# Mamba-2 blocks on 8 cores: B and C in one 32-column tile, C moved by a DMA, x projected in tiles of 32 tokens

## The chip, the cores and the metric

The kernel runs on the 8 cores of one Trainium2 chip, four cores for each of two images. The metric is the device time of one execution in microseconds, on the slowest core; lower is better. Engines are named as the profile does: PE is TensorE (PEld its weight loads), DVE is VectorE, ACT is ScalarE, POOL is GpSimd, SP is SyncE, which here issues DMAs only.

## What is computed

A 64x64 grid of tokens with 64 channels goes through four stages, each on the group-normed sum so far. Stage 0 is a small graph attention, stage 1 a selective scan, and stages 2 and 3 are two rounds each of a Mamba-2 block over columns and one over rows. That makes eight blocks, and the change touches only them. Cut to what matters, a block is:

```python
zxbcdt = x @ Win                      # x: sequences of 64 tokens, 64 channels, rms-normed
z   = zxbcdt[..., :128]
xBC = silu(causal_conv(zxbcdt[..., 128:288], Wconv, bconv))
xh, Bm, Cm = x part (8 heads of 16), B part (16), C part (16)
dt  = softplus(zxbcdt[..., -8:] + dt_bias)
cum = cumsum(dt * -exp(A_log))
scores = einsum("bln,bsn->bls", Cm, Bm)[..., None] * decay(cum) * dt
y = einsum("blsh,bshp->blhp", scores, xh)   # and the same on the reversed sequence
y = rmsnorm((y + D * xh) * silu(z), gn_w) @ Wout
```

## The kernel before

A `call` is one block; there are eight, c = 0 to 7. A core holds half of a sequence's positions in each half of its partitions (NB = 2), so a call has 32 units of two sequences of 64 tokens; eight units are a *group*. Calls 0 to 6 have four groups, the last call has one, since a core then needs only its own rows.

**Front of a call.** The tokens are normed, dt and the decays are computed, split in three bf16 parts, written to DRAM (`keep_decays`, from the queues of SP and POOL) and loaded again in the layout of the decay matmuls (`decay_rows`, `decay_cols`, SP's queue). Beside that, PE projects z, and x, B and C of group 0.

**The loop.** Every engine then runs its own copy of a loop over `tau` from -9 to about 35; I call one value a *step*. What an engine does in a step is written by hand: `every(tau, 8, offset, groups)` gives the group whose turn comes at `8 g + offset`. Between the engines only semaphores count. In a step PE issues the log matmul of unit tau+2 (`decay_logs`), the distance matmul of unit tau+3 (both line 842), and the output `y` of unit tau-1 (line 887). Of one unit, the absolute value of the distances is taken by ACT (line 1227) or, for three units in eight, by DVE (1873); the log matmul waits for it. ACT then takes the exponential (1219 or 1223), DVE (1845) or POOL (1364) multiplies it by the scores, and y waits for that. Three banks of PSUM serve the units in turn.

Around this skeleton stands what the change touches. PE is an in-order engine in its matmuls, and each of the following has its step.

- `rows_of_x(g)`, on SP: four DMAs (lines 507, 508) lay the conv taps of a group's x in `XS[g % 2]`.
- `project_bc(g)`, on PE at 8g-7 (line 822): B and C of the two halves b are four column tiles of 32, 512 tokens each; B fills 16 of its 32 columns, C 16 of its own. It waits for `gm_ready` of the group before, since bank 6 holds that group's scores until then.
- `tanh_bc(g)`, on ACT at 8g-5 (1202 tanh, 1204 bias); `gate_b`, `gate_c` on DVE at 8g-4 (1768, 1771), 64 partitions x 512 each. C2 gets its rows from partitions 64 up, so B and C then lie on the same partitions.
- `scores(g)`, on PE at 8g-3 (833), 16 matmuls into bank 6; `scale_scores(g)`, on DVE at 8g-2 (1779).
- `project_x(k, half)`, on PE: k counts half groups, at 4k-6 and 4k-5 (808, two column tiles of 64 tokens; half 0 begins with a bias matmul over the bank, 803). ACT takes its tanh at 4k-4 (1196), DVE gates at 4k-3 (1752, two operations).
- `sum_squares(g)` (905) at 8g+14 waits for DVE's `join_squares` (1825); `project_out(g)` (917) at 8g+16; `scale_out(g)` (1799, four operations) at 8g+17 on DVE. ACT loads a table at steps 14, 16, 22, 24 and 28.
- `y_turned`: four DMAs on SP (538), first wanted by POOL at unit 20.

The matmuls of f32 operands show two records each in the trace.

## Time and profile before

| | |
|---|---|
| median of 3 runs | 1192.53 us (1192.21 to 1192.69) |
| the profiled execution | 1192.41 us |
| its span, slowest core (all: 1183.7 to 1190.6) | 1190.6 us |
| PE busy | 913.6 us, 77% |
| DVE busy | 873.1 us, 73% |
| ACT busy | 748.9 us, 63% |
| POOL busy | 599.5 us, 50% |
| granted PE clock, mean of the slowest core | 0.934 |

The eight calls take from about 384 us to the end. The busy shares are means over four stages of different kinds. Below, starts are in us from the start of the span, durations in us unless "mean ns" is said, and a square bracket after a row tells how long the engine had been idle before it and who ended that.

### The profile page before, as it was taken

The page shows a single profiled execution, that of the slowest core. Times are in us where ns is not written, and L with a number is a line of the kernel's source. Part 1 is how long each engine was busy: PE and PEld are TensorE (multiplying, and loading weights), DVE is VectorE, ACT ScalarE, POOL GpSimd, SP SyncE. Part 2 cuts the span into 40 slices and gives each one's busy share as a digit, 9 for nine tenths or more (in the row PEclk, how much of TensorE's full clock was granted, in tenths as well). Part 3 has the DMA queues.
Part 4 walks back from the last instruction along what each step waited for, and adds up shares of the span by engine and source line. Part 5 has one row for each costly group of instructions (what it writes and reads, how often), then busy time and mean ns, then how long its engine had stood idle before and what let it go on. Part 6 is the DMA issues. An engine that isn't in the chain of part 4 may idle for free.

```text
span 1190.6 us, 26851 instructions; the slowest of 8 cores (1183.7 to 1190.6 us)
## 1 busy us (share of the span) xinstructions
PE 913.6 (77%) x10758; PEld 448.7 (38%) x10758; DVE 873.1 (73%) x1396; ACT 748.9 (63%) x1279; POOL 599.5 (50%) x496
## 2 busy tenths in 40 slices
PE   2526777777655798799889878986998799799866
PEld 2212222222112354454435544543544354344434
DVE  3454999999994688667667866766686678767764
ACT  1027777878635577576756757674767567576744
POOL 0002787888771276257417734650574276246612
PEclk9998888888876999999999999997999999999997
DMA  7004555555535340151034014101510340142010
GB/s 248 0 1 57 67 71 66 66 63 66 67 47 176 69 89 4 46 109 31 2 79 99 9 45 97 44 2 47 108 31 2 90 89 7 45 89 53 2 30 20
DMA packets 115244, 69.48 MB, mean 58 GB/s; under 512 B 90096, under 2 KB 95888, under 8 KB 114096
## 3 DMA queue, kind: packets, MB, share of 16 engines
q1 hardware_dynamic: 111568, 64.85, 28.2%
q0 software_dynamic: 3552, 2.92, 1.0%
q8 instruction: 85, 1.39, 0.5%
q14 instruction: 39, 0.32, 0.1%
HBM read 22.85 MB, written 4.54 MB: 23 GB/s over the span
## 4 chain that ended last, share of the span: by engine, by line
PE 35%; DVE 19%; ACT 14%; issue 13%; POOL 12%; DMA 4%; SPq 2%; POOLq 0%; ACTq 0%; DVEq 0%
POOL Z L1318 10%; PE bank L842 7%; PE bank L808 6%; PE bank L887 4%; PE bank L905 2%; PE bank L822 2%; DMA block_weights<-callw 2%; DVE bank L1873 2%; ACT bank L1227 2%; DVE XP L1694 2%; ACT L1229 2%; DVE O L1825 1%; ACT SQ L1196 1%; PE bank L917 1%; PE bank L928 1%
## 5 line engine op out<-in xcount | busy, mean ns | idle before, releaser
L1358 POOL TENSOR_TENSOR SQ<-SQ,folded_weights 128x512 f32<-128x512 f32 x79 | 100.3, 1270 | 142.0 <-DVE SQ L1845 142.0
L1616 DVE TENSOR_TENSOR_SCAN Z<-SS,bank 128x512 f32<-128x512 f32 x128 | 154.8, 1210 | 0.0
L1318 POOL TENSOR_TENSOR Z<-Z,folded_weights 128x512 f32<-128x512 f32 x96 | 127.2, 1332 | 48.4 <-DVE Z L1616 48.4
L808 PE MATMUL bank<-folded_weights,work 128*64 128x128 f32 x1856 | 126.4, 280 | 0.0
L1119 ACT ACTIVATE SS<-extra,small 128x504 f32<-128x504 f32 x128 | 90.1, 712 | 51.8 <-DVE Z L1616 48.4
L1364 POOL TENSOR_TENSOR SQ<-O,SQ 128x512 f32<-128x512 f32 x86 | 109.3, 1274 | 19.5 <-ACT O L1223 18.8
L887 PE MATMUL bank<-SQ,work 128*32 128x64 f32 x3712 | 109.9, 224 | 0.0
L316 POOL DMA_DIRECT2D decays_kept<-extra x48 | 32.0, 671 | 152.6 <-ACT extra L1175 134.2
L808 PEld LDWEIGHTS bank<-folded_weights,work 128*64 128x64 f32 x1856 | 100.2, 138 | 21.0 <-issue 17.2
L1752 DVE SCALAR_TENSOR_TENSOR work<-SQ,bank 64x512 f32<-64x512 f32 x116 | 79.5, 685 | 30.1 <-ACT SQ L1196 28.6
L1219 ACT ACTIVATE bank<-bank 128x512 f32<-128x512 f32 x95 | 55.4, 583 | 69.1 <-PE bank L842 69.0
L690 PE MATMUL bank<-SS,channel_groups 128*128 128x512 f32 x128 | 78.4, 701 | 20.8 <-DVE Z L1616 18.6
L842 PE MATMUL bank<-SS,work 128*128 128x512 bf16 x232 | 89.4, 385 | 6.0 <-DMA SS<-decays_kept 5.9
L887 PEld LDWEIGHTS bank<-SQ,work 128*32 128x32 f32 x3712 | 74.7, 111 | 50.2 <-issue 44.3
L1227 ACT ACTIVATE bank<-bank 128x512 f32<-128x512 f32 x145 | 85.6, 590 | 9.6 <-PE bank L842 9.6
L1607 DVE TENSOR_TENSOR bank<-Y,bank 128x512 f32<-128x512 f32 x128 | 86.9, 679 | 1.1 <-PE bank L690 1.0
L1223 ACT ACTIVATE O<-bank 128x512 f32<-128x512 f32 x86 | 51.4, 598 | 54.2 <-PE bank L842 54.2
L1873 DVE TENSOR_TENSOR bank<-bank,constants 128x512 f32<-128x512 f32 x87 | 60.7, 698 | 32.4 <-PE bank L842 31.0
L1845 DVE TENSOR_TENSOR SQ<-bank,SQ 128x512 f32<-128x512 f32 x95 | 65.3, 687 | 22.6 <-PE bank L887 13.8
L1364 POOL TENSOR_TENSOR SQ<-SQ 128x512 f32<-128x512 f32 x51 | 64.9, 1272 | 28.8 <-ACT SQ L1223 18.8
L822 PE MATMUL bank<-work,folded_weights 128*32 128x512 f32 x464 | 60.8, 642 | 20.3 <-DMA work<-XP 20.3
L1761 DVE SCALAR_TENSOR_TENSOR Z<-bank,Z 128x512 f32<-128x512 f32 x58 | 40.1, 692 | 37.4 <-ACT bank L1240 36.3
(291 smaller groups left out, 2047.0 us busy)
## 6 DMA issues: line engine op xcount, KB each, us to landing
work<-XP SPq DMA_DIRECT2D x116, 134.0 KB, 2.4
extra<-SQ SPq DMA_DIRECT2D x32, 256.0 KB, 5.1
extra<-work SPq DMA_DIRECT2D x32, 256.0 KB, 5.0
Y<-Y SPq DMA_DIRECT2D x28, 256.0 KB, 4.2
block_weights<-callw SPq DMA_DIRECT2D x8, 735.0 KB, 5.0
decays_kept<-extra POOLq DMA_DIRECT2D x42, 64.0 KB, 3.0
work<-decays_kept SPq DMA_DIRECT2D x88, 24.0 KB
SS<-dec_rhs SPq DMA_DIRECT2D x2, 1024.0 KB, 6.5
```

The source lines that it names most:

```text
L808: last = mm(bank[3][64 * b:64 * b + 64, 128 * j:128 * j + 128], XS[(k // 2) % 2][b][:, PADL * q + at:PADL * q + at + L], w, start=False, s ...
L822: last = mm(bank[6][32 * j:32 * j + 32, :], wbc[t][:, 32 * j:32 * j + 32], src, start=(t == 0), stop=(t == 1), tile_position=(0, 32 * j), ...
L842: return mm(bank[u % 3], LHS[k][r][:, 2 * a:2 * a + 128], cols, start=(k == 0), stop=(k == 1), skip_group_check=True)
L887: last = mm(bank[4 + k % 2][32 * h4:32 * h4 + 32, a:a + 64], xs[:, 32 * h:32 * h + 32], by[:, 64 * h:64 * h + 64], start=first_ or skip_in ...
L1119: A(dA[te % 3][:, :, 1:L], dt_wide[te // 2 % 4].rearrange("p (s l) -> p s l", l=L)[:, :, 1:L], ACT.Exp, scale=negA[:, te % S1:te % S1 + 1] ...
L1227: A(bank[u % 3], bank[u % 3], ACT.Abs).then_inc(sg("abs_by_act"), 1)
L1318: g.tensor_tensor(hc[t_ % 11], hs[t_ % 4], c_rep[k % 2][t_ % 2], ALU.mult).then_inc(sg("s1_hc"), 1)
L1358: g.tensor_tensor(MM[u % 3], MM[u % 3], Dhalf, ALU.add).then_inc(sg("mixed"), 1)
L1364: product = g.tensor_tensor(MM[u % 3].rearrange("p (h l) -> p h l", l=L), DK[u % 3].rearrange("p (h l) -> p h l", l=L), GM[(u // 8) % 2][: ...
L1607: v.tensor_tensor(weighed(t_), b_rep[(t_ // S1) % 2][t_ % 2], bank[U_BANKS[t_ // 2 % 3]], ALU.mult).then_inc(sg("s1_dbu"), 1)
L1616: v.tensor_tensor_scan(hs[t_ % 4], decay1[t_ % 3], weighed(t_), 0.0, ALU.mult, ALU.add).then_inc(sg("s1_h"), 1)
L1873: v.tensor_tensor(grid(bank[u % 3]), grid(bank[u % 3]), C("toward").unsqueeze(1).broadcast_to([128, 8, L]), ALU.mult).then_inc(sg("abs_by_ ...
```

## The change

B and C of one batch half now share a column tile of 32 (B in 0 to 15, C in 16 to 31), and the four tiles are the two batch halves times the two halves of the group's eight positions, 256 tokens each. Weights and folded weights shrink from 128 to 32 columns. ACT's and DVE's operations run over 128 partitions x 256, the gate in one instead of two. B is then read where it lies, while C lies 16 partitions above it; a DMA copies `BC[16:128]` to `C2[0:112]`. Group 0's copy is issued from POOL's queue behind the decay stores, the others from SP's. BC and C2 have two buffers. The scores come in two parts of eight matmuls, and PE waits between them for its own first part.

The steps move: `project_bc` from 8g-7 to 8g-9, `tanh_bc` from 8g-5 to 8g-8, the gate from 8g-4 to 8g-7. `rows_of_x(g+1)` is issued before `rows_of_c(g)`. `project_x` uses four tiles of 32 tokens, twice as many matmuls of the same 128 columns. Some semaphores of the softplus are joined into one, with the same waits.

```diff
-            wbc = [FW[:, 256 + 128 * t:384 + 128 * t] for t in range(2)]
+            wbc = [FW[:, 256 + 32 * t:288 + 32 * t] for t in range(2)]
...
+                def rows_of_c(g):
+
+                    sp.wait_ge(sg("bc_ready"), c * NGROUP + g + 1)
+                    sp.dma_start(C2[g % 2][0:112, :], BC[g % 2][16:128, :]).then_inc(sg("c_rows"), 16)
...
                     rows_of_decay(1)
+                    rows_of_x(2)
+                    rows_of_c(1)
...
                 for g in range(2, groups):
-                    rows_of_x(g)
                     rows_of_decay(g)
+                    if g + 1 < groups:
+                        rows_of_x(g + 1)
+                    rows_of_c(g)
...
-                            for b in range(NB):
-                                last = mm(bank[3][64 * b:64 * b + 64, 128 * j:128 * j + 128],
-                                          XS[(k // 2) % 2][b][:, PADL * q + at:PADL * q + at + L], w, start=False,
-                                          stop=(at == 1), tile_position=(0, 64 * b), skip_group_check=True)
+                            for part in range(4):
+                                b, first = part // 2, PADL * q + at + 32 * (part % 2)
+                                last = mm(bank[3][32 * part:32 * part + 32, 128 * j:128 * j + 128],
+                                          XS[(k // 2) % 2][b][:, first:first + 32], w, start=False,
+                                          stop=(at == 1), tile_position=(0, 32 * part), skip_group_check=True)
...
-                            src = XS[g % 2][j % 2].rearrange("p (q l) -> p q l", l=PADL)[:, :, at:at + L]
-                            last = mm(bank[6][32 * j:32 * j + 32, :], wbc[t][:, 32 * j:32 * j + 32], src,
+                            part, b = divmod(j, NB)
+                            src = XS[g % 2][b].rearrange("p (q l) -> p q l", l=PADL)[:, 4 * part:4 * part + 4, at:at + L]
+                            last = mm(bank[6][32 * j:32 * j + 32, 0:QW], wbc[t], src,
...
                     pe.wait_ge(sg("bc_ready"), c * NGROUP + g + 1)
-                    for u in range(8):
-                        for b in range(NB):
...
+                    if g == 0:
+                        pe.wait_ge(sg("first_c_rows"), (c + 1) * 16)
+                    else:
+                        pe.wait_ge(sg("c_rows"), (c * (NGROUP - 1) + g) * 16)
+                    for part in range(2):
+                        if part == 1:
+                            pe.wait_ge(sg("scored"), 2 * (c * NGROUP + g) + 1)
+                        for u in range(4):
...
-                    g = every(tau, 8, -7, groups)
+                    g = every(tau, 8, -9, groups)
                     if g is not None and g > 0:
                         project_bc(g)
...
-                    g = every(tau, 8, -5, groups)
+                    g = every(tau, 8, -8, groups)
                     if g is not None and g > 0:
                         tanh_bc(g)
...
+                pool.wait_ge(sg("bc_ready"), c * NGROUP + 1)
+                pool.dma_start(C2[0][0:112, :], BC[0][16:128, :]).then_inc(sg("first_c_rows"), 16)
...
-                    for offset, work_ in ((-4, gate_bc), (-2, scale_scores)):
+                    for offset, work_ in ((-7, gate_bc), (-2, scale_scores)):
```

On PE, the second call, steps -1 to 1. Before, line 808 is a half of x, 887 is y, 822 is the B/C projection:

```order
L842 MATMUL bank1<-Z,work 128x512 [waits abs_by_act]
L842 MATMUL bank2<-SS,work 128x512
L808 MATMUL bank3<-folded_weights1,work 64x128 x8
L842 MATMUL bank2<-Z,work 128x512 [waits abs_by_dve]
L842 MATMUL bank0<-SS,work 128x512 [waits multiplied]
L842 MATMUL bank0<-Z,work 128x512 [waits abs_by_dve]
L842 MATMUL bank1<-SS,work 128x512 [waits multiplied]
L887 MATMUL bank4<-SQ,work 32x64 [waits mixed,x_ready,z_copied]
L887 MATMUL bank4<-SQ,work 32x64 x7
L822 MATMUL bank6<-work,folded_weights1 32x512 [waits gm_ready,x_rows1]
L822 MATMUL bank6<-work,folded_weights1 32x512 x7
```

After, the same steps, with these lines now numbered 861 (842), 818 (808), 906 (887) and 833 (822):

```order
L861 MATMUL bank1<-Z,work 128x512 [waits abs_by_act]
L861 MATMUL bank2<-SS,work 128x512
L833 MATMUL bank6<-work,folded_weights1 32x256 [waits gm_ready,x_rows1]
L833 MATMUL bank6<-work,folded_weights1 32x256 x7
L818 MATMUL bank3<-folded_weights1,work 32x128 x16
L861 MATMUL bank2<-Z,work 128x512 [waits abs_by_dve]
L861 MATMUL bank0<-SS,work 128x512 [waits multiplied]
L861 MATMUL bank0<-Z,work 128x512 [waits abs_by_dve]
L861 MATMUL bank1<-SS,work 128x512 [waits multiplied]
L906 MATMUL bank4<-SQ,work 32x64 [waits mixed,x_ready,z_copied]
L906 MATMUL bank4<-SQ,work 32x64 x7
```

The projection has moved from behind the first y to ahead of the half of x in step -1. It moves in the same way from step 9 to 7 and from 17 to 15.

On ACT, the second call, steps -1 to 2. Before, line 1196 is the tanh of x, 1202 and 1204 are tanh and bias of B and C:

```order
L1219 ACTIVATE bank0<-bank0 128x512 [waits decay_logs]
L1223 ACTIVATE O<-bank1 128x512 [waits mixed,decay_logs]
L1196 ACTIVATE SQ<-bank3 128x512 [waits x_ready,x_projected]
L1223 ACTIVATE O<-bank2 128x512 [waits mixed,decay_logs]
L1227 ACTIVATE bank0<-bank0 128x512 [waits distances]
L1223 ACTIVATE SQ<-bank0 128x512 [waits mixed,decay_logs]
L1227 ACTIVATE bank1<-bank1 128x512 [waits distances]
L1240 ACTIVATE bank7<-Z 128x512 [waits z_ready,z_copied]
L1219 ACTIVATE bank1<-bank1 128x512 [waits decay_logs]
L1202 ACTIVATE SQ<-bank6,small 128x512 [waits bc_ready,bc_projected]
L1204 ACTIVATE bank6<-bank6,block_weights1 128x512 [waits bc_tanh]
```

After, the pair (now 1221 and 1223) stands behind the tanh of x (1215), ahead of the next exponential (1242) and absolute value (1246):

```order
L1238 ACTIVATE bank0<-bank0 128x512 [waits decay_logs]
L1242 ACTIVATE O<-bank1 128x512 [waits mixed,decay_logs]
L1215 ACTIVATE SQ<-bank3 128x512 [waits x_ready,x_projected]
L1221 ACTIVATE SQ<-bank6,small 128x256 [waits bc_ready,bc_projected]
L1223 ACTIVATE bank6<-bank6,block_weights1 128x256 [waits bc_tanh]
L1242 ACTIVATE O<-bank2 128x512 [waits mixed,decay_logs]
L1246 ACTIVATE bank0<-bank0 128x512 [waits distances]
```

It has moved three steps earlier, from step 3 to step 0; so do its twins, from 11 to 8 and from 19 to 16.

## Rows read from the trace of the kernel before

**Rows 1.** The page: part 1, and one group of its part 5

```profile
PE 913.6 (77%) x10758; PEld 448.7 (38%) x10758; DVE 873.1 (73%) x1396; ACT 748.9 (63%) x1279; POOL 599.5 (50%) x496
...
L887 PE MATMUL bank<-SQ,work 128*32 128x64 f32 x3712 | 109.9, 224 | 0.0
```

**Rows 2.** Chain of waits, front of the second call: start, us, what

```profile
507.19 3.09 DMA decays_kept<-extra
...
514.71 2.27 DMA work<-decays_kept
```

**Rows 3.** Timeline of PE and ACT, second call, step 12: start, us, engine, line

```profile
545.35 0.39 PE L842 MATMUL bank<-Z,extra 128*128 128x512 bf16 x1
...
545.78 0.60 ACT L1223 ACTIVATE O<-bank 128x512 f32<-128x512 f32 x1 [0.28 <-PE bank L842]
546.27 0.59 ACT L1227 ACTIVATE bank<-bank 128x512 f32<-128x512 f32 x1
...
546.92 0.39 PE L842 MATMUL bank<-Z,extra 128*128 128x512 bf16 x1 [0.38 <-ACT bank L1227]
```

**Rows 4.** Timeline, second call, steps 16 to 20, ACT, DVE and PE

```profile
555.51 0.60 ACT L1223 ACTIVATE SQ<-bank 128x512 f32<-128x512 f32 x1 [0.31 <-PE bank L842]
...
558.05 1.39 DVE L1752 SCALAR_TENSOR_TENSOR work<-SQ,bank 64x512 f32<-64x512 f32 x2 [1.62 <-ACT SQ L1196]
...
565.25 0.39 PE L842 MATMUL bank<-Z,work 128*128 128x512 bf16 x1 [0.36 <-DVE bank L1873]
```

**Rows 5.** Timeline of PE, second call, steps -1, 6 to 9 and 13

```profile
519.52 1.09 PE L808 MATMUL bank<-folded_weights,work 128*64 128x128 f32 x16
...
533.08 0.43 PE L887 MATMUL bank<-SQ,work 128*32 128x64 f32 x16
533.44 0.38 PE L803 MATMUL bank<-folded_weights 32*128 32x512 bf16 x1
533.75 1.09 PE L808 MATMUL bank<-folded_weights,work 128*64 128x128 f32 x16
534.78 0.39 PE L842 MATMUL bank<-Z,extra 128*128 128x512 bf16 x1
...
538.86 0.43 PE L887 MATMUL bank<-SQ,work 128*32 128x64 f32 x16
539.11 1.92 PE L822 MATMUL bank<-work,folded_weights 128*32 128x512 f32 x16
540.96 0.39 PE L842 MATMUL bank<-Z,extra 128*128 128x512 bf16 x1
...
547.81 1.15 PE L833 MATMUL bank<-extra,work 32*64 32x64 f32 x32
548.92 0.39 PE L842 MATMUL bank<-Z,work 128*128 128x512 bf16 x1
```

**Rows 6.** Timeline of ACT, second call, steps 8 and 9

```profile
537.85 0.59 ACT L1196 ACTIVATE SQ<-bank 128x512 f32<-128x512 f32 x1
538.76 0.60 ACT L1223 ACTIVATE O<-bank 128x512 f32<-128x512 f32 x1 [0.31 <-PE bank L842]
```

**Rows 7.** Groups by line, 480 to 1190 us: busy us, mean ns, idle before

```profile
L1202 ACT ACTIVATE SQ<-bank,small 128x512 f32<-128x512 f32 x25 | 17.1, 683 | 0.1
...
L1768 DVE SCALAR_TENSOR_TENSOR work<-SQ,bank 64x512 f32<-64x512 f32 x25 | 16.8, 670 | 15.9 <-ACT bank L1204 15.9
...
L1275 ACT ACTIVATE O<-bank,constants 128x256 f32<-128x256 f32 x16 | 7.6, 473 | 10.1 <-PE bank L928 10.1
...
L1687 DVE TENSOR_TENSOR O<-bank,O 128x256 f32<-128x256 f32 (+1 forms) x7 | 3.0, 423 | 16.7 <-ACT O L1166 16.7
```

**Rows 8.** DMA issues: SP in the second call's front; the page's part 6

```profile
517.00 0.60 SPq L508 DMA_DIRECT2D work<-XP  x1
...
work<-XP SPq DMA_DIRECT2D x116, 134.0 KB, 2.4
...
decays_kept<-extra POOLq DMA_DIRECT2D x42, 64.0 KB, 3.0
```

More of the change, by code:

```diff
@@ L207, in program @@
         XS = [[work[:, 2048 + SEQS * (2 * i + b):2048 + SEQS * (2 * i + b + 1)] for b in range(2)] for i in range(2)]
-        BB = work[:, 4192:4704]
+        BC = [work[:, 4192 + 256 * i:4448 + 256 * i] for i in range(2)]
         LHS = [[t.bitcast(BF16) for t in (work[:, 5216:5728], work[:, 5728:6240])],
@@ L214, in program @@
                  for i, name in enumerate(NAMES)}
-        C2 = extra[:, 2304:2816]
-        TX, TBC = SQ[:, 0:512], SQ[:, 512:1024]
+        C2 = [extra[:, 2304 + 256 * i:2560 + 256 * i] for i in range(2)]
+        TX, TBC = SQ[:, 0:512], SQ[:, 512:768]
         GM = [SQ[:, 1024 + 512 * i:1536 + 512 * i] for i in range(2)]
@@ L829, in scores @@
                     pe.wait_ge(sg("bc_ready"), c * NGROUP + g + 1)
-                    for u in range(8):
-                        for b in range(NB):
-                            h, a = slice(32 * b, 32 * b + 32), slice(64 * u, 64 * u + 64)
-                            last = mm(bank[6][64 * b:64 * b + 64, a], BB[h, a], C2[h, a], start=True, stop=True,
-                                      tile_position=(32 * b, 64 * b), skip_group_check=True)
-                    last.then_inc(sg("scored"), 1)
+                    if g == 0:
[6 more added lines that the diff above has]
+                        for u in range(4):
+                            for b in range(NB):
+                                j, a = NB * part + b, slice(64 * u, 64 * u + 64)
+                                h, to = slice(32 * j, 32 * j + 16), 256 * part + 64 * u
+                                last = mm(bank[6][64 * b:64 * b + 64, to:to + 64], BC[g % 2][h, a], C2[g % 2][h, a],
+                                          start=True, stop=True, tile_position=(32 * j, 64 * b), skip_group_check=True)
+                        last.then_inc(sg("scored"), 1)
                 def decay_matmul(u, k):
@@ L1010, in softplus_exp @@
                 act.wait_ge(sg(prefix + "_added"), base + 1)
-                A(e, v, ACT.Abs, bias=bias).then_inc(sg(prefix + "_abs"), 1)
-                act.wait_ge(sg(prefix + "_abs"), base + 1)
-                A(e, e, ACT.Exp, scale=-1.0).then_inc(sg(prefix + "_e"), 1)
-                act.wait_ge(sg(prefix + "_e"), base + 1)
-                A(r, e, ACT.Ln, bias=two).then_inc(sg(prefix + "_log"), 1)
-                act.wait_ge(sg(prefix + "_log"), base + 1)
+                A(e, v, ACT.Abs, bias=bias).then_inc(sg(prefix + "_exp"), 1)
+                act.wait_ge(sg(prefix + "_exp"), 4 * base + 1)
+                A(e, e, ACT.Exp, scale=-1.0).then_inc(sg(prefix + "_exp"), 1)
+                act.wait_ge(sg(prefix + "_exp"), 4 * base + 2)
+                A(r, e, ACT.Ln, bias=two).then_inc(sg(prefix + "_exp"), 1)
+                act.wait_ge(sg(prefix + "_exp"), 4 * base + 3)
                 A(r, r, ACT.Exp, scale=-1.0).then_inc(sg(prefix + "_exp"), 1)
@@ L1865, in call @@
                         scale_out(g)
-                    for offset, work_ in ((-4, gate_bc), (-2, scale_scores)):
+                    for offset, work_ in ((-7, gate_bc), (-2, scale_scores)):
                         g = every(tau, 8, offset, groups)
-                        if g is not None and (g > 0 or offset != -4):
+                        if g is not None and (g > 0 or offset != -7):
                             work_(g)
@@ L2048, in _block @@
     g["cxa"], g["cxb"] = pair(3, 2, taps[:, 0:128]), pair(1, 0, taps[:, 0:128])
[L2049 to L2055 removed]
+    g["cbca"], g["cbcb"] = pair(3, 2, taps[:, 128:160]), pair(1, 0, taps[:, 128:160])
+    g["wbc"] = np.concatenate([Win[:, 256:288]] * 2)
     g["bx"] = np.broadcast_to(bconv[0:128], (32, 128))
[L2058 to L2060 removed]
+    g["bbc"] = np.tile(bconv[128:160], 4)
     for hd in range(2):
```

38 lines of the change are left out of this document (11 added, 27 removed).

## Prediction, made before the change was run

> **What bounds the kernel now.** I read the page's busy shares first: TensorE leads with 77% [rows 1], so a cut of its work looks like time won. The share is a mean over stages, though. Only the eight calls are touched; seven have four groups, the last has one. I followed one call, the second, in the chain of waits and in the timeline of each engine, and the same gaps return in the fifth. Three regimes follow one another in a call.
>
> Its *front*, up to the first `decay_logs`, hangs on DMAs: the last parts of the decays are written out by 510.3, SyncE then issues the loads, and the last load lands at 517.0 [rows 2]. TensorE has nothing better to do until then.
>
> The *first half* (steps -2 to 13 of the loop over `tau`) is mostly TensorE back to back. But a step also has a floor: distance, absolute value, log. ScalarE exponentiates from 545.78 and takes the absolute value from 546.27 (0.59), and only then TensorE starts the next step at 546.92; this step had begun at 545.35, so the floor is 1.57 us [rows 3]. A step with less TensorE work than that gets no shorter.
>
> The *second half* (14 to 29) runs from TensorE into ScalarE and then VectorE: step 16's exponential starts 0.31 after ScalarE was ready for it, the table load and a tanh follow, VectorE has idled 1.62 before its gate at 558.05, and TensorE waits for VectorE at 565.25 [rows 4]. From 558.05 to there VectorE is the bound.
>
> **The change part by part.** The profiled execution took 1192.41 us, of which its span is 1190.6 and 1.8 lies around it, 0.1 below the median of 1192.53, so the sum is made against 1192.41.
>
> *B and C projected at half width.* One projection of a group is 16 records of 512 columns, 539.11 to 540.96: 1.85 [rows 5]. Four tiles share the array, so a record costs about 0.107. Half the columns give 0.053 each, 0.85 for the 16. The old places are steps 1, 9 and 17; the new ones are -1, 7 and 15, directly ahead of an x half of the same tile shape. An insertion costs 0.85 + 0.03 = 0.88.
>
> The three insertions all land on steps that TensorE bounds: step 7, for one, has today its x half at 533.75 and the next step's first matmul right behind it at 534.78 [rows 5], and behind step 15 ScalarE is the one that waits, 0.31 [rows 4]. So +2.64 per call.
>
> The removals are worth less. In step 9, with the projection gone, TensorE needs only 0.9 us and the floor decides. ScalarE now has the tanh and the bias of B and C directly behind its x tanh of 537.85, at 538.34. With a bias 512 columns take ScalarE 0.68 and 256 take 0.47 [rows 7], so 0.47 for the tanh, 0.03 of handover, 0.36 until the bias lets the next one start: 539.20. The exponential that started at 538.76 [rows 6] is late by 0.44; the absolute value starts 0.49 behind it, takes 0.59 [rows 3] and ends at 540.29, and TensorE goes on at 540.34 where it went on at 540.96 [rows 5]. That is 0.62 won, not 1.85. Step 1 is built alike: -1.24 for the two. In step 17 nothing is won, as VectorE is the bound until 565.25 and TensorE already waited 0.36 for it [rows 4].
>
> *VectorE.* Two gates of 64 partitions (0.67 each) become one of 128x256, 0.42 by an operation of that size [rows 7]. In steps 4 and 12 the old ones lay beside TensorE's work. In the third group the new one stands at step 17, in the stretch that VectorE bounds: +0.42; the old pair (1.36) leaves step 20, but the x gate behind it then waits for ScalarE's x tanh, which the 0.42 has also delayed. I take zero net, with -0.9 and +0.4 as ends.
>
> *x in tiles of 32 tokens.* A half is 16 records at two tiles now, 32 records at four tiles after. Today's takes 1.03 (533.75 to 534.78), 0.85 of it streaming. The y matmuls are the nearest rows with four tiles: 16 records of 64 columns in 0.25, at most 0.016 each, with as many weight loads; twice the columns gives 0.027, and 32 of them 0.85 again. So the streaming is equal. What changes is the switch of tile shape: from y to the bias matmul it is 0.36, from y to the B/C projection, the same shape, 0.25. That is 0.11 less for a half that follows y or the projection directly, and 0.03 less at its end: -0.14. A half with the bias ahead keeps the first switch: -0.03 [rows 5]. Six halves of the first kind and four of the second lie on the bound: -0.96. The Trainium skill, "TensorEngine Tiling (Array Packing)", Key Properties, says that a new tiling mode drains the engine and a new tile does not; the 0.11 above agrees.
>
> *Scores in two parts.* 32 records take 1.11 (547.81 to 548.92) [rows 5]. Between the parts TensorE now waits for its own last record: a record lasts 0.22 from start to end where the next could start after 0.03, [rows 1], and a handover from engine to engine is some 0.06 (546.86 to 546.92) [rows 3]. No row shows such a wait. Bounds are 0.1 and 0.5; I take 0.3, the record's length plus a handover. It counts in steps 5 and 13 (in the latter y, the gate and the joined squares follow it): +0.6. In step 21 VectorE still has its work; at the front the decays cover it.
>
> *The C rows.* At the front the Pool queue sends them after the last decay store. The last store has landed at 510.3; a Pool DMA issued only then, at 3.0 to land, is there at 513.3, before the 517.0 of the decays, so nothing is lost; without that cover a late row would cost up to 1 us per call [rows 2, 8]. Within a call SyncE sends them a full four steps before the scores, which covers 0.6 of issue and 2.4 of landing [rows 8]. Ahead of them SyncE now has group 2's x rows, and behind them the four Y transfers, which nobody wants before unit 20.
>
> *x rows of group 1.* The projection at step -1 wants them two steps earlier. The last is issued at 517.00 and lands 2.4 later, 519.4 [rows 8]; TensorE gets there about 519.5, where today's x half starts [rows 5]. By the same count the other calls wait 0 to 0.5: +0.2.
>
> *Front work.* ScalarE's tanh and bias of group 0 shrink by 0.4, TensorE's projection by 0.9; both lie under the decay loads [rows 2]: zero.
>
> Per call: 2.64 - 1.24 - 0.96 + 0.6 + 0.2 = +1.24. Seven calls: +8.7. The last call, one group, pays the wait in its scores: +0.3. Sum 1192.41 + 9.0 = **1201.4**.
>
> **Rivals.** *TensorE's work counts in full.* If the removed projections had each kept the next step waiting, the three would give 0.86 each, 2.58, the halves 0.96, against 0.8 for waits: -2.74 per call, 1173. For it speaks that the next matmul does follow today's projection without a gap, at 540.96 [rows 5]. Against it stand the floor and step 17. Weaker forms of it lie between 1173 and 1190.
>
> *Half way.* If either ScalarE's detour in steps 1 and 9 is hidden (each then falls to the floor, another -0.45), or step 15's insertion is covered (-0.88), the sum is +0.35 per call: 1195; with both it is -0.53, 1189. So this case is centred within 0.2% of before.
>
> *The x halves get dearer.* They have twice the matmuls and weight loads. If a record is paced not by columns but as in the score matmuls, (1.11 - 0.14)/32 = 0.030 [rows 5], a half costs +0.12, ten of them 1.2, and if the switch saves nothing another 0.96: 3.4 per call, 1216. It decides as soon as a record takes more than 0.027. The Trainium skill, "TensorE: Matmul & The Clock Gate", Part 3, The mechanism, says that a weight load overlaps running matmuls only if its row group differs, and all these tiles use every row. By that rule the loads would be exposed. The y rows, with a load for every record inside 0.016, speak against it [rows 5].
>
> *The C rows come late* and the change is a wait: scores would stand on a DMA in the trace. Four steps of lead make this unlikely; it costs some us and is part of the slow side.
>
> **How the numbers follow.** The first, 1201.4, has its own range of 1196 to 1207 (self-wait 0.1 to 0.5, insertions 0.75 to 1.0) and a chance of 0.50. Half way, 1189 to 1196: 0.17, of which 0.15 is within 0.2%. Dearer x or late rows, 1207 to 1218: 0.17. TensorE in full, 1173 to 1189: 0.16. A range of 1188 to 1212 holds the first two, two thirds of the third, and the edge of the last: about 0.8. A measurement of this kernel can tell some 0.2% (2.4 us) from no change. Faster 0.18, same 0.15, slower 0.67.
>
> **What would show it.** In the trace after: B/C projections of 0.85 to 0.9 at steps -1, 7 and 15, with no gap behind them; steps 1 and 9 of about 2.0 us instead of 2.6, with ScalarE's exponential late behind the bias; an x half of 0.9 without and 1.0 with the bias; a hole of 0.25 to 0.4 between the two parts of the scores; the group of steps 14 to 21 longer by about 0.75. I am wrong if steps 1 and 9 shrink to 1.6, if step 15's insertion leaves VectorE's gate where it was, if an x half exceeds 1.1, or if TensorE waits for C rows.

## The result, and the profile after

The changed kernel takes **1213.6 us** (median; 1211.9 to 1218.3), the kernel before 1192.4 beside it: 1.019 times as long, interval 1.015 to 1.023. The direction was forecast, the size (+9, it was +21) was not, and 1213.6 lies just above the range of 1188 to 1212. Now and then an execution runs in a slower state, with one half of the cores at a lower granted clock; the times, ratios and intervals below are of the other executions.

Page of the kernel after, part 1 (as in [rows 1]): busy time, share, instructions.

```profile
PE 903.8 (75%) x12614; PEld 460.9 (38%) x12614; DVE 842.1 (70%) x1367; ACT 736.2 (61%) x1279; POOL 608.0 (50%) x504
```

TensorE is busy 10 us less than before and VectorE 31 less, yet the span of the slowest core is 19 us longer (1209.5 against 1190.6). Busy time doesn't tell where the time went; steps do. I took the start of each step's first decay matmul from the TensorE timelines of all eight cores and seven full calls (56 of each step). Here are the mean lengths in us where they differ; the other steps agree within 0.03, but for 22 with 4.66 and 4.49, and 28 with 3.08 and 3.14.

```
step      -1     1     2     3     5     7     9    11    13    14    15    17    19    21    23   sum of -2..28
before  1.56  2.64  2.24  2.15  2.00  2.15  2.63  2.15  2.00  4.03  2.14  2.62  2.78  2.00  2.20   70.1
after   3.91  2.01  2.93  2.09  2.26  2.86  2.01  2.00  2.26  3.19  2.85  2.12  3.32  2.55  2.00   73.0
```

3.0 us per call, seven calls: 21, on the mean of the cores. The fronts between the calls are equal within 0.2 us. Most of the small terms are where the forecast put them. Timeline of PE, kernel after, second call of core 1, step 7, and the scores of step 13 (to be held against [rows 5]):

```profile
542.48 1.05 PE L833 MATMUL bank<-work,folded_weights 128*32 128x256 f32 x16
543.35 1.06 PE L818 MATMUL bank<-folded_weights,work 128*32 128x128 f32 x32
544.33 0.39 PE L861 MATMUL bank<-Z,extra 128*128 128x512 bf16 x1
...
554.44 1.43 PE L852 MATMUL bank<-extra,work 16*64 16x64 f32 x32
555.80 0.39 PE L861 MATMUL bank<-Z,work 128*128 128x512 bf16 x1
```

The projection takes 0.87 (543.35 - 542.48), the x half behind it 0.98 (32 records), where the 16 records of before took 1.03; the scores take 1.36 instead of 1.11. ACT in the same call, steps 8 and 9 (as [rows 6]):

```profile
545.25 0.59 ACT L1215 ACTIVATE SQ<-bank 128x512 f32<-128x512 f32 x1
545.73 0.48 ACT L1221 ACTIVATE SQ<-bank,small 128x256 f32<-128x256 f32 x1
546.24 0.45 ACT L1223 ACTIVATE bank<-bank,block_weights 128x256 f32<-128x256 f32 x1
546.61 0.59 ACT L1242 ACTIVATE O<-bank 128x512 f32<-128x512 f32 x1
```

The exponential stands behind the tanh and the bias of B and C, as forecast, and the step lasts 2.01. What wasn't forecast is at steps -1 to 2 of the same call:

```profile
522.64 0.38 PE L861 MATMUL bank<-SS,work 128*128 128x512 bf16 x1
524.40 1.07 PE L833 MATMUL bank<-work,folded_weights 128*32 128x256 f32 x16 [1.38 <-DMA work<-XP]
525.29 1.05 PE L818 MATMUL bank<-folded_weights,work 128*32 128x128 f32 x32
...
527.67 0.39 PE L861 MATMUL bank<-Z,work 128*128 128x512 bf16 x1 [0.79 <-DVE bank L1886]
...
529.69 0.60 PE L861 MATMUL bank<-Z,work 128*128 128x512 bf16 x1 [1.05 <-ACT bank L1246]
...
531.77 1.72 PE L818 MATMUL bank<-folded_weights,work 128*32 128x128 f32 x32
```

TensorE waits 1.38 for group 1's x rows. Then come the idle 0.79 and 1.05 of steps 0 and 1, and from 529.69 every matmul is slow: 0.60 for a record of 0.39, 1.72 for the x half of 1.08. The chain of waits of that call names the transfer: issued at 520.67, landed 3.68 later.

```profile
520.05 0.58 SPq L507
520.63 0.04 issue
520.67 3.68 DMA work<-XP
```

Windows of the same core and call: PE, PEld, DVE, ACT and POOL busy, granted clock, DMA share.

```profile
526.00:528.00 2.00, 1.21 (x18) 0.30 (x8) 0.88 (x2) 1.30 (x3) 0.56 (x1) 1.00 0.31 66
528.00:530.00 2.00, 0.95 (x19) 0.40 (x18) 1.96 (x4) 1.97 (x6) 1.43 (x2) 0.93 0.92 214
530.00:532.00 2.00, 2.00 (x26) 0.73 (x28) 1.03 (x4) 1.92 (x5) 1.03 (x2) 0.50 0.60 133
532.00:534.00 2.00, 2.00 (x38) 1.29 (x32) 0.65 (x1) 0.15 (x1) 1.92 (x2) 0.72 1.20 194
```

The clock is at 0.50 of full speed, 1.2 GHz instead of 2.4, behind the idle stretch. In 27 of the 56 calls step 2 is over 0.6 longer than its median of 2.23, and in these the granted clock over the first 2.23 us of the step is 0.50 to 0.67; in the other 29 it is 1.00. Before, step 2 is long in none. The idle times ahead of it are nearly the same in both kinds of call (0.79, then 1.05 and 1.03 on the mean), so what decides between them is not seen here.

### The profile page after: what moved, and what is told of

Same layout as the page of the kernel before. It is cut to its first block, busy times and chain, and to the rows that moved or that the text cites. A ratio compares the mean times of both kernels' runs of the same rounds, so it can differ in the third digit from the quotient of the medians.

```text
span 1209.5 us, 30585 instructions; the slowest of 8 cores (1198.8 to 1209.5 us)
## 1 busy us (share of the span) xinstructions
PE 903.8 (75%) x12614; PEld 460.9 (38%) x12614; DVE 842.1 (70%) x1367; ACT 736.2 (61%) x1279; POOL 608.0 (50%) x504
## 3 DMA queue, kind: packets, MB, share of 16 engines
q8 instruction: 99, 1.62, 0.6%
## 4 chain that ended last, share of the span: by engine, by line
PE 34%; DVE 17%; issue 14%; ACT 13%; POOL 11%; DMA 6%; SPq 4%; ACTq 0%; POOLq 0%; DVEq 0%
POOL Z L1337 10%; PE bank L818 6%; PE bank L861 6%; PE bank L906 4%; PE bank L924 2%; DMA work<-XP 2%; PE bank L852 2%; ACT bank L1246 2%; DVE XP L1715 2%; DMA decays_kept<-extra 2%; DMA block_weights<-callw 2%; SPq L332 2%; PE bank L833 2%; ACT SQ L1215 2%; ACT L1248 1%
## 5 line engine op out<-in xcount | busy, mean ns | idle before, releaser
L818 PE MATMUL bank<-folded_weights,work 128*32 128x128 f32 x3712 | 141.0, 302 | 0.0
L818 PEld LDWEIGHTS bank<-folded_weights,work 128*32 128x32 f32 x3712 | 112.2, 122 | 22.6 <-issue 16.9
L861 PE MATMUL bank<-Z,work 128*128 128x512 bf16 x120 | 48.5, 405 | 38.2 <-ACT bank L1246 22.2
L861 PE MATMUL bank<-Z,extra 128*128 128x512 bf16 x112 | 43.9, 392 | 29.7 <-ACT bank L1246 18.4
```

Source lines behind the costliest of these rows:

```text
L818: last = mm(bank[3][32 * part:32 * part + 32, 128 * j:128 * j + 128], XS[(k // 2) % 2][b][:, first:first + 32], w, start=False, stop=(at = ...
L861: return mm(bank[u % 3], LHS[k][r][:, 2 * a:2 * a + 128], cols, start=(k == 0), stop=(k == 1), skip_group_check=True)
```

## Experiments

Ratios are against the kernel before on the same chip, with their intervals; steps are means over 8 cores and 7 calls, as above.

### The late rows and the clock

**early_x1.** The x rows of group 1 leave SyncE's queue first.

```
 rows_of_x(0)
+if groups > 1:
+    rows_of_x(1)
 keep_decays(sp, "M", c)
...
 if groups > 1:
-    rows_of_x(1)
     rows_of_decay(1)
```

> The changed kernel, but SyncE issues the x rows of group 1 right behind those of group 0, ahead of all decay stores and loads. Theory A (late x rows of group 1, and the half clock that follows TensorE's wait for them, are what my forecast of 1201 lacks): in the changed kernel step -1 lasts 4.09 us and step 2 3.29, where steps with the same work take about 2.5 (1.56 plus the projection's 0.88) and 2.23; so both fall to these, 2.6 per call, 17 to 18 over seven calls: 1195 (1191 to 1200). Rival B (the inserted and split TensorE work costs more than I said, and the wait is only where TensorE would idle anyway): the wait moves on to steps 0 and 1, the time stays at 1208 or more. If the four DMAs ahead of the decay stores delay the front, every call loses up to 0.4 and the time is some 3 above A's.

Measured 1201.85, 1.0097 (1.0082 to 1.0112), just above theory A's range. Step -1 fell to 2.53 and its wait for the x rows is gone. That speaks for theory A against B: the wait was a cost of its own, which did not move on to steps 0 and 1 (1.40 and 2.02). What is left, 1.0%, is about what the forecast had for the inserted work. But the gain is 12, not 17. Step 2 fell only to 2.53, as the clock still fell ahead of it in 13 of 56 calls, and step 28 rose from 3.14 to 3.41.

**filled_wait.** The wait is filled with matmuls. `keep_clock(n, b)`, a helper that both kernels already have for other places, issues n bf16 matmuls of 128x512 into bank b, whose result nobody reads.

```
 def project_bc(g):
-    pe.wait_ge(sg(f"x_rows{g % 2}"), (c * 2 + g // 2 + 1) * 64)
     if g >= 1:
         pe.wait_ge(sg("gm_ready"), c * NGROUP + g)
+    if g == 1:
+        keep_clock(6, 6)
+    pe.wait_ge(sg(f"x_rows{g % 2}"), (c * 2 + g // 2 + 1) * 64)
```

> The changed kernel, but at step -1 TensorE runs six matmuls of 128 x 512 into the free bank of B and C before it waits for the x rows of group 1 (their results are overwritten). At 0.22 us each they fill 1.3 us of the wait and add nothing that is read. Theory A with the clock as a cause of its own: the granted clock stays up behind step -1, step 2 falls from 3.29 to 2.23 while step -1 stays at about 4.1 (up to 0.5 longer in calls where the rows come early): 1213.6 - 7 = 1206 (1203 to 1210). If the low clock has nothing to do with the idle time: 1213 to 1217.

Measured 1213.6 (1212.1 to 1218.3), 1.0216 (1.0189 to 1.0243): my version of the clock theory, the wait of step -1 as the cause, falls. Timeline of PE, filled_wait, core 7, second call:

```profile
520.73 1.46 PE L654 MATMUL bank<-constants 128*128 128x512 bf16 x6
522.12 1.07 PE L835 MATMUL bank<-work,folded_weights 128*32 128x256 f32 x16
...
525.39 0.39 PE L863 MATMUL bank<-Z,work 128*128 128x512 bf16 x1 [0.79 <-DVE bank L1888]
...
527.40 0.61 PE L863 MATMUL bank<-Z,work 128*128 128x512 bf16 x1 [1.04 <-ACT bank L1248]
```

TensorE works without a hole up to step 0, and yet the clock is low at 527.40 here, and in 26 of 56 calls, where the changed kernel had 27. The idle times of steps 0 and 1 are left. Step 1 had the projection of B and C until the change took it out.

**filled_01.** So these were filled instead.

```
+if tau in (0, 1) and groups > 1:
+    keep_clock(3 + tau, 7)
```

> The changed kernel, but TensorE runs three idle matmuls of 128 x 512 at the end of step 0 and four at the end of step 1, into a bank that nobody uses then. Theory A2 (formed on the run with the wait filled: there step 2 still took 3.3 us and the granted clock fell only after the idle 0.79 and 1.04 us of steps 0 and 1, from which the B and C projection has gone): step 2 falls to 2.23 in all calls, about 1 us per call: 1206 (1203 to 1209). If the clock falls for the idle time of step -1 alone, or without regard to TensorE's idle time: 1212 to 1217.

Measured 1204.1, 1.0115 (1.0086 to 1.0144). Step 2 is 2.23 in all 56 calls: 1.54 us of useless matmuls per call, and the kernel is 9.5 us faster. The clock explains 0.8 per call of it (steps 2 and 3), 5.6 us; step -1 also was shorter here (3.43 instead of 3.91), as the x rows landed late in 14 of 56 calls only, instead of in 54. That is told under x_alone.

**early_filled** has the edits of early_x1 and filled_01.

```
+if groups > 1:
+    rows_of_x(1)
 keep_decays(sp, "M", c)
...
+if tau in (0, 1) and groups > 1:
+    keep_clock(3 + tau, 7)
```

> The changed kernel with both repairs together: group 1's x rows sent early, and TensorE kept at work at the end of steps 0 and 1 by seven idle matmuls. Theory A plus A2: what remains is the forecast's sum without its 0.2 for x rows and with step 14's gain: step -1 2.4 to 2.5, step 2 2.23 in all calls: 1201.85 - 1.3 = 1200.5 (1198.5 to 1202). If clock and wait were two faces of one cost, the two repairs would add up to less than the better one: 1202 to 1204.

Measured 1203.5, 1.0097 (1.0064 to 1.0129), its runs from 1198.7 to 1208.8. Step -1 is 2.48 and step 2 2.23, as expected, but the time didn't come down below early_x1's, and by itself lies where the rival (one cost with two faces) had put it. The steps speak against that rival: both repairs are there in full, and the steps add up to 0.39 less per call than early_x1's. What grew is step 28, now 3.50: in 20 of 56 calls it takes some 4.5 instead of 2.94, at a granted clock of 0.50 to 0.57.

**all_filled** adds to early_filled three matmuls each at the end of steps 25 to 27.

```
+if groups > 1 and tau in (25, 26, 27):
+    if tau == 25:
+        pe.wait_ge(sg("gm_ready"), c * NGROUP + 4)
+    keep_clock(3, 6)
```

> early_filled (1203.5) with three more idle matmuls of 128 x 512 at the end of each of steps 25, 26 and 27. In early_filled step 28 takes some 4.5 instead of 2.94 us in 20 of 56 calls (8 cores, 7 calls), in apart_filled, with such fillers, in none. Theory A2: the same here, 0.56 per call on the mean and up to four calls on a slow core: 1198.5 (1196 to 1200.5). Rival (fillers only shift where the clock falls): 1202 or more.

Measured 1198.4, 1.0063 (1.0038 to 1.0087), as expected. Step 28 is 2.94 in all calls. Both places show the same: the clock fell behind steps with idle times of 1.2 us or less, and with work put into them it stayed up. The idle times ahead of step 28 (0.60, 0.60 and 1.19) are the same in calls where it stayed up; what decides between them is open.

**x_alone** asks why the rows land in 3.7 us: SyncE holds the decay loads behind them back.

```
 rows_of_x(1)
+sp.wait_ge(sg("x_rows1"), (c * 2 + 1) * 64)
 rows_of_decay(1)
```

> The changed kernel, but SyncE issues the decay loads of group 1 only when the x rows of group 1 have landed. Theory D (the x rows land 3.7 instead of 2.4 us after their issue because the decay loads issued right behind them share the DMA engines): landing falls to 2.4 and step -1 from 3.91 to 2.6 to 2.9 on the mean, the time to about 1204 (1201 to 1207), if the later decay loads are still in time for step 5. Rival (they are slow for another reason): landings and step -1 stay, 1211 to 1216, or more if the decay loads are now late.

Measured 1216.5 (1211.7 to 1223.3), 1.017 (1.012 to 1.023); step -1 3.94. Theory D falls. Over the 56 calls, the last of group 1's four x transfers landed 2.42 to 2.51 after its issue in the kernel before, and later than 3.0 in 54 of them in the changed one (median 3.78), with or without loads behind it.

The traces say more. Among a core's DMA packets are some of the kind `instruction`, mostly of 16 KB: the program's own code, which the change makes longer (26851 instructions on the page before, 30585 after). These are the pages' lines of them (packets, MB, share), before and after:

```profile
q8 instruction: 85, 1.39, 0.5%
```

```profile
q8 instruction: 99, 1.62, 0.6%
```

In all 54 late landings such a packet was under way between issue and landing; on core 1, second call, it ran from 522.09 to 523.00, in the middle of the 3.68. In the kernel before, none of the 56 transfers met one in its first 1.9 us. Over all 17 traces and every group's x rows, 963 of the 1050 transfers that met such a packet in their first 1.9 us took over 3.0, and 30 of the 2688 others. x4_alone, below, has the DMAs and waits of the kernel before, and code for twice as many x matmuls: there group 1's rows are late in 51 of 56 calls. So the cause in sight is code that is loaded just then; that the length of the program ahead decides which transfer it meets is my reading. No run shifts the code on purpose, so this is well supported, not shown.

### Parts of the change alone

**x4_alone.** The kernel before with x in tiles of 32 tokens.

```
-for b in range(NB):
-    last = mm(bank[3][64 * b:64 * b + 64, 128 * j:128 * j + 128],
-              XS[(k // 2) % 2][b][:, PADL * q + at:PADL * q + at + L], w, start=False,
-              stop=(at == 1), tile_position=(0, 64 * b), skip_group_check=True)
+for part in range(4):
+    b, first = part // 2, PADL * q + at + 32 * (part % 2)
+    last = mm(bank[3][32 * part:32 * part + 32, 128 * j:128 * j + 128],
+              XS[(k // 2) % 2][b][:, first:first + 32], w, start=False,
+              stop=(at == 1), tile_position=(0, 32 * part), skip_group_check=True)
```

> The kernel before, with x alone projected in tiles of 32 tokens (32 matmuls per half at four tiles instead of 16 at two). My forecast: equal streaming and one switch of tile shape less; here B and C keep their 32-column tiles too, so four halves per call save 0.14 and the rest 0.03, less only in the stretches that TensorE bounds: -0.5 to -1 per call, 1186 (1184 to 1190). Rival (a record of 128 columns at four tiles costs more than half of one at two tiles): +1.2 to +3.4 per call, 1200 to 1216.

Measured 1185.6, 0.9956 (0.9939 to 0.9974). Steps 3, 7, 11 and 15 are 0.15 to 0.16 shorter, step 23 by 0.22. Step 14 is 0.17 longer, which is told below.

**split_alone.** The kernel before with the scores in two parts.

```
+for part in range(2):
+    if part == 1:
+        pe.wait_ge(sg("scored"), 2 * (c * NGROUP + g) + 1)
-    for u in range(8):
+    for u in range(4 * part, 4 * part + 4):
...
```

> The kernel before, with the scores alone in two parts, the second behind a wait for the first. The trace of the changed kernel shows steps 5 and 13 longer by 0.25 (2.00 to 2.25), so +0.5 per call and 1192.4 + 3.6 = 1196 (1194 to 1198). If that step grows for another reason (the wait for C rows, four row tiles instead of two), it stays at 1192.5.

Measured 1194.3, 1.0037 (1.0024 to 1.0050). Steps 5 and 13 are 0.26 longer. But step 14 is 0.26 shorter (3.77), so what step 13 loses comes back there; and step 28 is 0.28 longer, at the low clock in 15 of 56 calls, which is part of the time.

**gates_early** was to test step 14's gain: the kernel before with the gates at offset -5 instead of -4.

> The kernel before, with VectorE's two gates of B and C one step earlier (steps 3, 11, 19 instead of 4, 12, 20) and nothing else. In the changed kernel step 14 lasts 3.19 instead of 4.02 us, which I had not forecast: the joined squares that TensorE waits for there take VectorE 0.68 instead of 1.22. Theory C: the gates' 1.36 us in step 12 push VectorE's work in steps 13 and 14 into the time of GpSimd's addition, beside which it runs slower; moved away, step 14 falls to 3.2 to 3.5, -0.5 to -0.8 per call, 1191.4 - 5 = 1186 (1185 to 1188). Rival: the gain in step 14 comes from something else of the change (the smaller gate, the x gate's time): 1191 to 1192.

Measured 1266.3, 1.061. The test was at fault: ScalarE's tanh and bias stand in that same step, behind its other work, so VectorE's queue waited for them, and its part of the absolute values with it (steps 3, 11 and 19 at 4.50 each). Step 14 is no shorter either, 4.48, though the joined squares in it take 0.91 (median). **gates_5** moves ScalarE's part along:

```
-g = every(tau, 8, -5, groups)
+g = every(tau, 8, -6, groups)
...
-for offset, work_ in ((-4, gate_bc), (-2, scale_scores)):
+for offset, work_ in ((-5, gate_bc), (-2, scale_scores)):
```

> The kernel before, with the tanh of B and C on ScalarE and their two gates on VectorE both one step earlier (tanh 2, 10, 18, gates 3, 11, 19), so that the gates no longer wait for ScalarE as in gates_early. Theory C: in step 14 of the kernel before, VectorE's joined squares start 0.6 us behind a GpSimd addition of 1.27 and take 1.22 instead of 0.68; with the gates gone from step 12, VectorE comes first and step 14 falls from 4.03 to 3.2 to 3.5: -0.5 to -0.8 per call, 1191.5 - 5 = 1186.5 (1185 to 1189). Rival: the order of the two engines stays, step 14 at 4.0, 1191 to 1193.

Measured 1218.6, 1.023 (1.021 to 1.025), dearer than expected, as steps 3, 11 and 19 pay 1.14, 1.14 and 1.41 for gates that now stand ahead of the absolute values. But step 14 is 3.26 instead of 4.03, and that was the question. Timelines of step 14, second call; first the kernel before, core 6, DVE and then POOL:

```profile
550.71 1.22 DVE L1825 TENSOR_TENSOR O<-O 128x512 f32<-128x512 f32 x1
```

```profile
550.11 1.27 POOL L1370 TENSOR_TENSOR SQ<-SQ,folded_weights 128x512 f32<-128x512 f32 x1
```

Then gates_5, core 6, the same two:

```profile
561.77 0.68 DVE L1825 TENSOR_TENSOR O<-O 128x512 f32<-128x512 f32 x1
```

```profile
561.87 1.71 POOL L1370 TENSOR_TENSOR SQ<-SQ,folded_weights 128x512 f32<-128x512 f32 x1
```

Then the kernel after, core 1:

```profile
556.85 0.68 DVE L1843 TENSOR_TENSOR O<-O 128x512 f32<-128x512 f32 x1
```

```profile
556.98 1.69 POOL L1391 TENSOR_TENSOR SQ<-SQ,folded_weights 128x512 f32<-128x512 f32 x1
```

Whoever starts first runs at its own pace (0.68 or 1.27), the other stretches by its wait: VectorE to 1.22, GpSimd to 1.7. VectorE's addition is the one that TensorE waits for. With the gates gone from step 12 it comes first. Over the 56 calls its median is 1.57 in the kernel before, 0.93 in gates_5 and 0.68 in the changed kernel. The Trainium skill, "SBUF — State Buffer", Who interferes with whom, says that a VectorE instruction with both inputs in the SBUF contends with a GpSimd instruction that reads the SBUF, and that the order of issue decides who is held up. The rows above agree: GpSimd is done at 550.11 + 1.27 = 551.38 and VectorE at 551.93, 0.55 later, most of the 0.68 that it takes alone.

The 0.17 that x4_alone loses in step 14 and the 0.26 that split_alone wins there are something else: the joined squares take 1.57 in both, as in the kernel before. TensorE came to them earlier or later by about as much and waited for the same end.

### Other places for the projection

**back_7.** The changed kernel with projection, tanh and gate at offsets -7, -6 and -5 instead of -9, -8 and -7, so the projection is where it was before (the three pairs below, in this order).

```
-g = every(tau, 8, -9, groups)
+g = every(tau, 8, -7, groups)
...
-g = every(tau, 8, -8, groups)
+g = every(tau, 8, -6, groups)
...
-for offset, work_ in ((-7, gate_bc), (-2, scale_scores)):
+for offset, work_ in ((-5, gate_bc), (-2, scale_scores)):
```

> The changed kernel with the projection of B and C, its tanh and its gate put back to steps 1, 9, 17 (8g-7), 2, 10, 18 and 3, 11, 19: nothing is inserted at -1, 7, 15 and group 1's x rows are not wanted early. Theory A (the move is what costs, the half width itself gains): against the changed kernel step -1 falls from 4.09 to 1.56, step 2 from 3.29 to 2.23, steps 7 and 15 by 0.86 each, steps 1 and 9 from 2.01 to the floor or to 1.8: -5.5 per call, 1175 (1171 to 1182), so faster than before. The C rows have only two steps (some 3.6 us) from the gate to the scores, for 3.0 of issue and landing; if they are late, up to 0.5 per group more. Rival (the change is dearer for its kinds of matmuls, transfers and waits wherever it stands): 1195 or more.

Measured 1194.7, 1.0034 (1.0014 to 1.0053), cores between 1172 and 1195: the time lies far above theory A's range, at the rival's. Steps -1 and 1 are 1.63 and 1.76 and steps 7 and 15 2.00, as theory A says, and the mean of the cores' spans is 1179.9 where it was 1186.7 before. But other costs came, and they fall on the slowest core. The gate has only two steps of lead, and the C rows are late in some calls (step 13 is over 0.6 longer in 4 of 56). Core 1, first call:

```profile
444.38 1.85 PE L852 MATMUL bank<-extra,work 16*64 16x64 f32 x32 [3.13 <-DMA extra<-work]
446.16 0.61 PE L861 MATMUL bank<-Z,work 128*128 128x512 bf16 x1
```

And steps 21, 22 and 28 are long, at the low clock, in 18 to 24 of 56 calls. Step 19 is 4.01, as VectorE's gate stands there now.

**shift_8.** early_x1 with offsets -8 (projection), -7 (tanh) and -6 (gate), and the folding of the next weights at step 3.

```
-g = every(tau, 8, -9, groups)
+g = every(tau, 8, -8, groups)
...
-g = every(tau, 8, -8, groups)
+g = every(tau, 8, -7, groups)
...
-if tau == 1 and c + 1 < 8:
+if tau == 3 and c + 1 < 8:
     fold_out(c + 1)
...
-for offset, work_ in ((-7, gate_bc), (-2, scale_scores)):
+for offset, work_ in ((-6, gate_bc), (-2, scale_scores)):
```

> The kernel with early x rows (1201.9), but the projection of B and C stands at steps 0, 8, 16, its tanh at 1, 9, 17, its gate at 2, 10, 18 (and the folding of the next call's output weights moves from step 1 to step 3 on ScalarE). Theory A: steps 0 and 8 are held up by their floor of abs and log, TensorE idles 0.8 us in each, so the 0.88 costs about 0.1 there; steps -1 and 7 fall by 0.9 each, 1 and 9 by 0.45, step 15 by 0.4 or more; -2.9 per call, 1182 (1177 to 1186), and no half clock at step 2. Rival (the floor is not a floor, each step just sums TensorE's work): 0.9 goes in and out, 1199 to 1203.

Measured 1175.9, 0.9872 (0.9843 to 0.9901), a little below the range expected. The projection costs step 0 only 0.14 (1.40 to 1.54) and step 8 0.36; steps -1, 1, 7 and 9 are 1.64, 1.57, 2.00 and 1.57. Step 16 pays 1.09, and steps 15, 17 and 19 give back 0.86, 0.55 and 0.52. So the floor is a floor: of 0.88 of work put into steps 0 and 8, 0.14 and 0.36 are paid. What the move of the folding gave was not measured alone.

**shift_8_apart.** The scores' first part moves one step ahead.

```
-g = every(tau, 8, -3, groups)
-if g is not None:
-    scores(g)
+for part in range(2):
+    g = every(tau, 8, part - 4, groups)
+    if g is not None:
+        scores(g, part)
```

> The same as shift_8, and the scores' first part stands at the end of step 4, 12, 20 and -4, the second where it was. The second part then finds the first one done: no hole of 0.3 between them, and the first part's 0.55 falls into the idle time of the floor step 4 (12). Steps 5 and 13 fall from 2.26 by 0.6 to 0.7, steps 4 and 12 rise by at most 0.15: -1 per call, 1175 (1170 to 1180). If the C rows are late at step 4: the gain is lost, 1182 or more.

Measured 1171.1, 0.9833 (0.9802 to 0.9864). Steps 4 and 5 are 1.73 and 1.84 instead of 1.57 and 2.26; step 5 falls by 0.42, less than the 0.6 expected. PE, core 1, second call, with step 0 and steps 4 and 5:

```profile
516.32 1.07 PE L834 MATMUL bank<-work,folded_weights 128*32 128x256 f32 x16
517.32 0.39 PE L861 MATMUL bank<-Z,work 128*128 128x512 bf16 x1
...
518.89 0.39 PE L861 MATMUL bank<-Z,work 128*128 128x512 bf16 x1 [0.60 <-ACT bank L1247]
...
524.24 0.68 PE L852 MATMUL bank<-extra,work 16*64 16x64 f32 x16
...
525.75 0.68 PE L852 MATMUL bank<-extra,work 16*64 16x64 f32 x16
```

**apart_late_x.** The same, x rows in the late place again.

```
-if groups > 1:
-    rows_of_x(1)
 keep_decays(sp, "M", c)
...
 if groups > 1:
+    rows_of_x(1)
     rows_of_decay(1)
```

> shift_8_apart (1171.07) with group 1's x rows sent where the change sends them, behind the first decay loads. The projection that wants them now stands one step later (0, not -1). Step -1 still lasted 4.09 for them in the changed kernel, 1.55 more than its work; one step's 1.55 of lead takes that up on the mean, and only the calls with the latest rows wait: 1172 to 1176. If the early rows were of no use there: 1171 +- 1; if the rows are as late as before however late they are wanted: 1181.

Measured 1187.5, 0.9966 (0.9936 to 0.9996), above all expectations. The x rows cost nothing where they were expected to (steps -1 and 0 are 1.62 and 1.62): one step of lead suffices. It is the C rows that are late, which stand behind them in the same queue: steps 4 and 12 are 2.13 and 2.23 instead of 1.73 and 1.76. The queue is the main reason: group 1's copy is issued 1.7 us before step 4 (median) instead of 2.9, while it lands in 2.5 after its issue in both. In 16 of 56 calls it also lands late, each time beside a packet of code. Waits of PE on core 1, total, times and longest, of apart_late_x:

```profile
PE bank L851 <- DMA extra<-work: 12.4, 10, 4.2
```

and of shift_8_apart:

```profile
PE bank L852 <- DMA extra<-work: 5.8, 1, 5.8
```

**apart_filled.** shift_8_apart with three matmuls each at steps 19, 25, 26 and 27.

```
+if groups > 1 and tau in (19, 25, 26, 27):
+    if tau == 19:
+        pe.wait_ge(sg("bc_ready"), c * NGROUP + 4)
+    if tau == 25:
+        pe.wait_ge(sg("gm_ready"), c * NGROUP + 4)
+    keep_clock(3, 6)
```

> shift_8_apart with three idle matmuls of 128 x 512 each at the end of steps 19, 25, 26 and 27, where TensorE idles about 0.8 us per step. In shift_8_apart step 28 takes 4.5 instead of 2.94 in about one call in four, at half the clock; on the slowest core two of seven. Theory A2 (the low clock follows such stretches of short idle times): that goes, -2 to -3 us, 1168.5 (1167 to 1171), best of all. Rival: the low clock comes from elsewhere (the front), and the fillers delay what follows: 1171 to 1174.

Measured 1170.1, 0.9809 (0.9777 to 0.9842): step 28 was slow in 15 of 56 calls and is in none, and the median is the lowest of all. From shift_8_apart, 1.0 away, it can't be told apart by the time. Both beat both kernels.

## Why the prediction was wrong

*Insertions.* Forecast 0.88 each. The projection measures 0.87, steps 7 and 15 grow by 0.71 net of their cheaper x half, and step -1, without the wait, by 0.85 (early_x1, by medians: 1.56 to 2.41). Steps 17 to 22 gave back some and took some; 15 to 22 together, by medians, +0.77 against 0.88 - 0.14. Right in the sum, but not step by step: step 17, where nothing was to be won, fell by 0.50, and step 19, behind the gate put at zero net, grew by 0.54; that these cancel is luck. The sign given, steps 14 to 21 longer by 0.75, read 0.45, as step 14 fell. Two slips of the working changed nothing: the row at 533.75 is step 6's, not step 7's (step 7's half runs from 535.90 with the next step right behind it at 536.93), and 0.107 for a record is less than 1.85 / 16 = 0.116, which leaves out the last record's tail.

*Removals.* Forecast 2.63 to 2.01 in steps 1 and 9; both are 2.01. Right, and for the reason given. But that this also leaves TensorE idle behind an idle step 0 wasn't asked.

*x halves.* Forecast -0.96 per call; x4_alone gave -5.1 us, -0.73 per call. Where TensorE is the bound a half saves the 0.14 forecast, and 0.17 came back in step 14. The saving stands in the switch ahead of the half, so that its own records take 0.98 and not the 0.9 given as a sign. The rule by which the loads would be exposed did not show: 32 records with a load each take 0.98 where 16 took 1.03.

*Scores in parts.* Forecast 0.3 twice; 0.26 twice. Right in size. In split_alone step 13's came back in step 14, where TensorE waits for VectorE anyway, so there only step 5's counted; the sum had both.

*x rows of group 1.* **This step failed.** I took the landing of [rows 8], 2.4, for fixed, so that the rows would be there as TensorE arrives: +0.2 per call. TensorE did arrive 2.4 behind the last issue (523.0 - 520.67), but the rows landed after 3.7 there. The wait costs 1.4 on the mean (3.91 - 2.53), about 8 us more than forecast. A margin of zero had been taken as a margin, and the 2.4 held only as long as no packet of code met the transfer, and with the change's longer program one did in 54 of 56 calls (x_alone).

*Clock.* **A step that was missing.** Nothing in the forecast asked what emptier steps do to TensorE's clock: 0.7 per call in step 2 and 0.1 in step 3, and a share of steps 21 and 22, together some 6 to 8 us.

*Step 14.* Also missing, and a gain: -0.84 per call, -5.9 us. I put VectorE's gates at zero as they lay beside TensorE's work; through the order with GpSimd they reached into step 14. gates_5, which moves the gates and their tanh alone, took 0.77 off that step.

*Sum.* 9.0 forecast, plus 8 for the wait, plus 6 to 8 for the clock, minus 6 for step 14, gives 17 to 19 of the 21 measured; the x halves, 1 to 2 us dearer than forecast, are part of the rest, and what remains is open. That early_x1 takes just the 1201 forecast is partly chance: there the clock's cost (steps 2, 3, 21 and 28, about 0.9 per call) and step 14's gain cancel.

*Rivals.* TensorE's work in full and the dearer x halves are out, by steps 1 and 9 and by x4_alone. The late C rows didn't occur with four steps of lead; with two they did (back_7, and apart_late_x, where they stand behind the x rows in the queue).

## What to carry to other kernels

A transfer whose landing just meets its reader is a risk, not a hit: count with its spread, or send it earlier, as the issue costs nothing in a queue that waits anyway (early_x1). A spread read from one kernel's trace is that kernel's: a longer program loads its code at other times, and beside it a transfer lands later. Before moving work out of a latency-bound step ask what holds TensorE's clock there, and move it into a step that idles rather than into one that TensorE fills. Here moving the projection by one step more, from -1, 7 and 15 to 0, 8 and 16, with its rows sent early and one folding moved, turned +1.9% into -1.3%; the rows alone gave +1.0%.

## What the runs showed of the hardware

- The clock can fall to half inside a busy kernel: behind 0.79 and 1.05 us of waiting in two steps running it stood at half in step 2 of 27 of 56 calls, and with three and four matmuls of 0.22 put there, in none. The Trainium skill, "TensorE: Matmul & The Clock Gate", Part 1, says that a monitor sets the clock by how busy the array has been of late. filled_01 agrees: work that nobody reads kept it up, and step 2 fell from 2.93 to 2.23.
- VectorE's and GpSimd's additions on the SBUF hold each other up: 0.68 became 1.22, or 1.27 became 1.7, by who started 0.1 to 0.6 us earlier.
- The same 134 KB transfer lands after 2.4 us, but mostly after 3.0 to 4.5 when a packet of the program's code is under way beside it (963 of 1050 such transfers took over 3.0, against 30 of 2688 without); holding back the loads queued behind it changed nothing (x_alone).
